# A mixture-of-experts kernel: raw weight slices called for earlier, and operand stores and reloads split into seven transfers each

**Profiler page.** The page is one execution under the profiler, slowest core; times in us unless marked ns, Lnnn a source line. Parts: engine busy times, 40 slices in busy tenths (PEclk is TensorE's granted clock), DMA queues, the critical chain, the costliest instruction groups (busy, mean ns, idle before and its releaser), DMA issues.

```text
span 2187.5 us, 27766 instructions
## 1 busy us (share of the span) xinstructions
PE 2168.6 (99%) x9528; PEld 1789.6 (82%) x9528; DVE 1451.0 (66%) x2373; ACT 1185.9 (54%) x2190; POOL 0.2 (0%) x4
## 2 busy tenths in 40 slices
PE   9999899999999999999999999999999999999999
PEld 6888788888888888888888888888888888888887
DVE  8877466676677656766666667665776666765557
ACT  6656455555555555554555555555555455555554
POOL 0000000000000000000000000000000000000000
PEclk9999999999999999999999999999999999999999
DMA  5444743475344733483446634483257435572200
GB/s 215 172 177 176 278 172 140 182 248 216 153 174 163 292 131 122 167 297 157 171 180 219 258 120 170 167 296 151 108 192 275 178 153 192 184 283 91 100 30 39
DMA packets 65789, 393.21 MB, mean 180 GB/s; under 512 B 7472, under 2 KB 7472, under 8 KB 52784
## 3 DMA queue, kind: packets, MB, share of 16 engines
q1 hardware_dynamic: 65504, 390.92, 47.5%
q10 hardware_dynamic: 144, 0.52, 0.1%
HBM read 263.49 MB, written 130.02 MB: 180 GB/s over the span
## 4 chain that ended last, share of the span: by engine, by line
PE 96%; DMA 1%; DVE 1%; ACT 1%; issue 0%; SPq 0%; DVEq 0%; ACTq 0%
PE gu_ps L322 21%; PE gu_ps L324 20%; PE gu_ps L323 20%; PE down_ps L331 12%; PE down_ps L333 12%; PE down_ps L332 12%; DMA stage<-w 1%; ACT xop L431 0%; DVE w_lo L502 0%; ACT h L495 0%; ACT gu_ps L461 0%; DVE stage L502 0%; DVE h_lo L502 0%; DVE u L578 0%; DVE h L620 0%
## 5 line engine op out<-in xcount | busy, mean ns | idle before, releaser
L322 PE MATMUL gu_ps<-xop,w_hi 128*128 128x512 f32 x2016 | 786.7, 390 | 12.5 <-DVE u L606 8.6
L324 PE MATMUL gu_ps<-xop,w_hi 128*128 128x512 f32 x2016 | 784.9, 389 | 0.0
L323 PE MATMUL gu_ps<-xop,w_lo 128*128 128x512 f32 x2016 | 784.8, 389 | 0.0
L606 DVE TENSOR_TENSOR u<-p_sb,gu_ps 128x512 f32<-128x512 f32 x288 | 198.1, 688 | 647.5 <-PE gu_ps L324 646.9
L495 ACT ACTIVATE h<-gu_ps 128x512 f32<-128x512 f32 x288 | 172.3, 598 | 549.0 <-PE gu_ps L324 549.0
L322 PEld LDWEIGHTS gu_ps<-xop,w_hi 128*128 128x128 f32 x2016 | 378.8, 188 | 97.6 <-DVE u L606 9.2
L331 PE MATMUL down_ps<-h_hi,w_hi 128*128 128x512 f32 x1152 | 448.6, 389 | 1.4 <-DVE work L589 0.7
L333 PE MATMUL down_ps<-h_lo,w_hi 128*128 128x512 f32 x1152 | 448.5, 389 | 0.0
L332 PE MATMUL down_ps<-h_hi,w_lo 128*128 128x512 f32 x1152 | 448.4, 389 | 0.0
L324 PEld LDWEIGHTS gu_ps<-xop,w_hi 128*128 128x128 f32 x2016 | 378.8, 188 | 78.9
L323 PEld LDWEIGHTS gu_ps<-xop,w_lo 128*128 128x128 f32 x2016 | 379.0, 188 | 77.7
(11 more groups left out here) (34 smaller groups left out, 526.0 us busy)
## 6 DMA issues: line engine op xcount, KB each, us to landing
xop<-x_scratch SPq DMA_DIRECT2D x32, 3584.0 KB, 13.5
w_scratch<-split SPq DMA_DIRECT2D x128, 576.0 KB, 3.1
w_hi<-w_scratch SPq DMA_DIRECT2D x64, 576.0 KB, 5.2
w_lo<-w_scratch SPq DMA_DIRECT2D x64, 576.0 KB, 7.0
acc_scratch<-out_acc SPq DMA_DIRECT2D x32, 1024.0 KB, 4.9
out_acc<-acc_scratch SPq DMA_DIRECT2D x32, 1024.0 KB
stage<-w SPq DMA_DIRECT2D x72, 384.0 KB, 5.4
x_scratch<-xop SPq DMA_DIRECT2D x4, 3584.0 KB, 13.2
```

Of the source, the lines that this page charges most:

```text
L322: nc.tensor.matmul(out, w_hi[:, s, c], xop[:, x, b, 0], start=first, stop=False, skip_group_check=True)
L323: nc.tensor.matmul(out, w_lo[:, s, c], xop[:, x, b, 0], start=False, stop=False, skip_group_check=True)
L324: return nc.tensor.matmul(out, w_hi[:, s, c], xop[:, x, b, 1], start=False, stop=True, skip_group_check=True)
L606: nc.vector.tensor_tensor(u2[:, n % 2], p7_sb[:], gu_ps[:, BY, :], ALU.add).then_inc(u2_done, 1)
```

**Starting point.**

| | before |
|---|---|
| median of 3 runs | 2188.96 us (2188.58 to 2190.08) |
| the profiled execution, its time | 2189.35 us |
| its span in the trace | 2187.5 us |
| TensorE (PE) busy | 2168.6 us, 99% |
| VectorE (DVE) busy | 1451.0 us, 66% |
| ScalarE (ACT) busy | 1185.9 us, 54% |
| bytes moved | 393.21 MB, mean 180 GB/s |
| reload of the operands, `xop<-x_scratch` | 32 times 3584 KB |
| store of the operands, `x_scratch<-xop` | 4 times 3584 KB |
| raw slices, `stage<-w` | 72 times 384 KB |

**Computes.**

```python
def reference(x, fside_Bx8_0, condB_sharedgateprob, Wg, Wu, Wd, Sg, Su, Sd):
    ...
    g = jnp.einsum('bsd,edf->ebsf', h, Wg)
    u = jnp.einsum('bsd,edf->ebsf', h, Wu)
    expert_outs = jnp.einsum('ebsf,efd->ebsd', jax.nn.silu(g) * u, Wd)
    expert_output = jnp.einsum('be,ebsd->bsd', gating_probs, expert_outs)
    shared = jnp.einsum('bsf,fd->bsd', jax.nn.silu(h @ Sg) * (h @ Su), Sd)
    sg = shared_gate_prob[:, :, None]
    return (1.0 - sg) * expert_output + sg * shared
...
    x = x + _L0_cond_ref(x, ...)
```

**Change tried.**

1. A table `raw_loads` says at which unit of SyncE's loop each raw slice is called for: the unit after the one in which the last part of the slice two before it, which has the same place in `stage`, is made. Before, it was called for one unit ahead of its sums. It now also stands ahead of the other transfers of that unit.
2. The store of a group's operands is seven transfers of 512 KB, one for each operand. For the first group all seven are called for where the one was; for the others one stands in each of the units 0 to 6 of the group, where the one stood in unit 2.
3. The reload for the next group is seven transfers of 512 KB, one in each of the units 1 to 7 of the group, where the one stood in unit 1. TensorE waits for all seven at the start of a group, as it waited for the one.

```diff
--- before.py
+++ after.py
@@ -84,7 +84,7 @@
         gu_ps = ctx.enter_context(nc.psum_tensor("gu_ps", [P, 4, TB], F32))
         down_ps = ctx.enter_context(nc.psum_tensor("down_ps", [P, 2, K, TB], F32))
 
-        x_scratch = nc.dram_tensor("x_scratch", [NP, P, NX * 2 * TB], F32, kind="Internal").ap()
+        x_scratch = nc.dram_tensor("x_scratch", [NP, P, NX, 2 * TB], F32, kind="Internal").ap()
         w_scratch = nc.dram_tensor("w_scratch", [NF, 2, P, NOPER * P], F32, kind="Internal").ap()
         x_copy = nc.dram_tensor("x_copy", [NP - 2, 2, P, K, TB], F32, kind="Internal").ap()
         acc_scratch = nc.dram_tensor("acc_scratch", [NP, P, 2 * K * TB], F32, kind="Internal").ap()
@@ -166,6 +166,7 @@
                     ((), (), (), (T3,), (T1,), (T2, B11), (T4, B21), (B22,)))
         LO_STEPS = (((), (), (), (), (T3,), (T1,), (T2, B11, B21), (T4, B22)),
                     ((), (), (), (T3,), (T1,), (T2,), (T4, B11), (B21, B22)))
+        LO_ORDER = [sum(steps, ()) for steps in LO_STEPS]
 
         HI_FIRST = (B11, T3, T1, T2, B21, T4, B22)
         LO_FIRST = (B11, T3, T2, B21, T1, T4, B22)
@@ -191,6 +192,12 @@
         for k in range(NF, NE * NF):
             for what, n in zip(("sum", "hi", "lo"), prep_units(k)):
                 prepared[what, n] = k
+
+
+        raw_loads = {}
+        for k in range(NF, NE * NF):
+            n = NF - 1 + k - NF if k < NF + 2 else prep_units(k - 2)[2] + 1
+            raw_loads.setdefault(n, []).append(k)
 
         @block.sync
         def _(sp):
@@ -207,7 +214,7 @@
 
             def load_whole(g):
                 sp.wait_ge(p_done[3], (g - 1) * NF)
-                sp.wait_ge(x_stored[g % 2], 16)
+                sp.wait_ge(x_stored[g % 2], NX * 16)
                 sp.wait_ge(tokens_copied, 64)
                 for o, t, k in ((NX, 1, 0), (B22, 1, 1), (B11, 0, 0), (B21, 0, 1)):
                     sp.dma_start(whole(g, o), x_copy[g - 2, t][:, k]).then_inc(tokens_landed, 16)
@@ -237,14 +244,14 @@
                     sp.wait_ge(slot_landed[s], 32 * (e - 1))
                 sp.dma_start(w_scratch[s, 1], split[:, 1].bitcast(F32)).then_inc(split_lo_stored, 16)
 
-            def store_x(g):
-                sp.wait_ge(xlo_done, NX * (g + 1))
-                sp.dma_start(x_scratch[g], xop[:, g % 2].rearrange("p o h n -> p (o h n)").bitcast(F32)).then_inc(x_stored[g % 2], 16)
-
-            def load_x(g):
+            def store_x(g, o):
+                sp.wait_ge(xlo_done, lo_count(g, o))
+                sp.dma_start(x_scratch[g, :, o], xop[:, g % 2, o].rearrange("p h n -> p (h n)").bitcast(F32)).then_inc(x_stored[g % 2], 16)
+
+            def load_x(g, o):
                 sp.wait_ge(p_done[3], (g - 1) * NF)
-                sp.wait_ge(x_stored[g % 2], 32)
-                sp.dma_start(xop[:, g % 2].rearrange("p o h n -> p (o h n)").bitcast(F32), x_scratch[g % NP]).then_inc(x_landed[g % 2], 16)
+                sp.wait_ge(x_stored[g % 2], 2 * NX * 16)
+                sp.dma_start(xop[:, g % 2, o].rearrange("p h n -> p (h n)").bitcast(F32), x_scratch[g % NP, :, o]).then_inc(x_landed[g % 2], 16)
 
             def store_acc(g):
                 sp.wait_ge(acc_done[0], g + 1)
@@ -273,16 +280,19 @@
                 if n + 3 < NF:
                     load_raw(n + 3)
                 if n == 1:
-                    store_x(0)
+                    for o in LO_FIRST:
+                        store_x(0, o)
                 if n == 2:
                     for j in range(2 * (NP - 2)):
                         sp.dma_start(x_copy[j // 2, j % 2], x_dram[j + 4]).then_inc(tokens_copied, 16)
+                for k in raw_loads.get(n, ()):
+                    load_raw(k)
                 if 1 <= g < NP - 1 and f == 0:
                     load_whole(g + 1)
-                if 1 <= g < NP and f == 2:
-                    store_x(g)
-                if ("sum", n + 1) in prepared:
-                    load_raw(prepared["sum", n + 1])
+                if 1 <= g < NP:
+
+                    for o in LO_ORDER[g > 1][f:f + 1]:
+                        store_x(g, o)
                 if ("hi", n - 1) in prepared:
                     store_split_hi(prepared["hi", n - 1])
                 if ("lo", n - 1) in prepared:
@@ -290,8 +300,9 @@
                 k = n + NF - 3 if n >= 3 else -1
                 if k >= 0 and (n - 3) // NF % NP == NP - 1 and ((n - 3) // NF // NP + 1) < NE:
                     load_slot(((n - 3) // NF // NP + 1) * NF + (n - 3) % NF)
-                if f == 1 and NP <= g + 1 < NG:
-                    load_x(g + 1)
+                if NP <= g + 1 < NG and f >= 1:
+
+                    load_x(g + 1, f - 1)
                 if f == 3 and 1 <= g <= NG - NP:
                     store_acc(g - 1)
                 if f == 3 and NG - NP < g <= NG:
@@ -357,7 +368,7 @@
                     elif g % NP == 0:
                         pe.wait_ge(slot_landed[f], 32 * e)
                     if f == 0 and g >= NP:
-                        pe.wait_ge(x_landed[g % 2], 16 * ((g - NP) // 2 + 1))
+                        pe.wait_ge(x_landed[g % 2], NX * 16 * ((g - NP) // 2 + 1))
                     token_wait(n, B11)
                     if n > 0:
                         pe.wait_ge(s1_done, n)
```

**Estimate beforehand.** The prediction took TensorE to bound the kernel nearly everywhere: 2189.0 us less 7.7 us of stall and 2.2 us of low clock makes 2179.1, with 0 to 3 us allowed for a tighter end; it predicted 2179.2 us, range 2177.0 to 2184.0.

**After the run.** Slower: a run takes 1.8% more time than it did.

| | before | after |
|---|---|---|
| median | 2188.77 us (4 runs, 2187.78 to 2190.08) | 2228.0 us (4 runs, 2222.31 to 2230.6) |
| ratio to before, 95% interval | | 1.0176 (1.0163 to 1.0189) |
| span in the trace | 2187.5 us | 2227.0 us |
| mean granted TensorE clock in the trace | 0.998 | 0.991 |

The change makes the kernel slower by 1.8%, 39 us. The page of the kernel after: its busy times; the most waiting group of matmuls; the transfers, with count, KB and median us to landing.

A forecast was written before the change was run, and what follows sets the result against it.

The forecast's parts named there:

- a gain of 9.9 us: Fourth token group: the 7.7 us TensorE stall and 2.2 us lost at the low clock after it should both go.
- TensorE bounds the kernel: Nearly everywhere; a transfer matters only where TensorE ends up waiting for it, which the trace shows in one place.
- one wait can be won: Fourth token group: raw slice issued one unit earlier lands near 207 us, before VectorE wants it, removing TensorE's 7.71 us idle.
- both parts: Fourth token group: issuing the raw slice one unit earlier, and putting only 512 KB of each large transfer around it.
- the tighter end: Last unit of a group: seventh operand slice called for, in a pass's last group behind two weight reloads; 0 to 3 us.
- The strongest way to the other side: Seventh slice misses the group start in all eight passes, 2 us each, 16 us, 2195 us; slower overall given 0.06.
- earlier issue brings nothing: Outside the fourth group's wait: raw slices already come in time, so issuing them earlier gains nothing; bytes stay the same.

**Why the prediction was wrong.**

The prediction had a gain of 9.9 us and a small cost, and forecast 2179.2 us. The kernel took 2228.0 us, 1.8% more than before. The gain was right, the cost was not 0 to 3 us but 48.6 us.

**The main cause.** In the last group of each of the first eight passes the weights of the next pass are reloaded, and the DMA engines are already in use for most of the time. The change moved the operand reload for the next pass, which was called for in unit 1 of this group, into its units 1 to 7, so that the last slices came in among the weight reloads, and at seven of the eight pass ends it called for two more raw weight slices there. From 470 us to the end of the second pass at 500.7 us the DMA engines went from a share of 0.85 and 299 GB/s to 1.02 and 394 GB/s, full. TensorE waits for the seventh slice at the start of each pass, 33.2 us in all. With nothing else changed but the seven reloads of that one group called for together in its unit 1, the kernel took 2179.4 us instead of 2228.0.

**Right: TensorE bounds the kernel, and one wait can be won.** In the fourth group a raw slice stood behind 7168 KB of operands and took 23 us, TensorE stood idle for 7.7 us, and 2.2 us more went at the low clock. With the raw slices called for by the new table alone the kernel took 2179.3 us, 9.7 us under the 2189.0 us before (predicted: 9.9). The page "DMA: Bandwidth & Descriptors" of the Trainium skill, section "Two DMAs through the same engine are not ordered", says that within one queue of one DMA engine the descriptors, the pieces of a transfer, start in order, but that a later one may be done before the write of an earlier one is. The traces are in line with it on both counts: issued 1.8 us earlier, ahead of the operands, the slice landed in 3.4 us instead of 23.1, and with the operand slice called for first in its unit a weight reload issued 2.1 us behind it landed 0.4 us before it.

**Not seen: each part does this alone.** The prediction put the gain down to both parts. With the stores and reloads split and the raw slices called for as before, the wait was gone too. As either part was enough, the other had nothing left to win there, and the splitting and spreading brought the cost.

**The step that failed: the price of the tighter end.** The prediction saw that the seventh slice is called for in the last unit of a group, behind two weight reloads, and allowed 0 to 3 us in all. It took its price from the median landing of a weight reload, 7.0 us, against a unit of 7.5 us. A median over the whole kernel says little about its busiest stretch: there the seventh slice took 8.8 to 14.4 us, 10.8 at the end of the second pass, and it was issued only 6.5 to 7.1 us before TensorE was ready for it. So it was late at every pass end. What fills it is seen in the order of issue. SyncE reaches the last but one unit only when VectorE has made a low part (3 us into the unit), and then eight transfers, 4.4 MB, go out in 5.1 us. At 420 GB/s they take 10.5 us. The first of them, a raw slice, was issued only 12.2 us before TensorE needed the last (at 500.75 us), and itself took 6.3 us to land against 3.4 us in a quiet stretch, so some 3 us of work already stood ahead. A sum of bytes over the stretch, in place of a latency, would have warned: before, 299 GB/s went through the 30.7 us up to the pass end, 9.2 MB; at 420 GB/s it holds 12.9 MB. Five operand slices (2.6 MB) and the two raw slices (0.8 MB, the first issued at 467.2, just ahead of the stretch) bring the 9.2 to 12.6 MB, which leaves less than 1 us of slack for whatever is issued last. (12.1 MB had gone through by 500.7 us, and the rest came after.) The sum warns but doesn't price the wait: without the two raw slices it leaves 2.6 us of slack, and TensorE still waited 1.8 us at this pass end. The page "DMA: Bandwidth & Descriptors" of the Trainium skill, section "Where 436 GB/s comes from", puts the ceiling of the fabric at 435 GB/s and the share of one core in the memory, which it takes to bind such transfers, at about 358. These traces, with one core at work, go by the first: 417 and 418 GB/s in the two full stretches from 488.5 to 504.4 us, and 394 over the 30.7 us.

**The strongest way to the other side was the right one, and too cheap.** The prediction named it: the seventh slice misses the start in all eight passes, 2 us of waiting and low clock each, 2195 us. The waits were 1.8 to 7.7 us, 4.1 us in the mean. Against the kernel with the seven reloads together in unit 1 (span 2177.6 us), the span of 2227.0 us is 49.4 us longer: 33.2 us are idle time, and 16.2 us are left for the low clock behind it (an estimate from the granted clock after the seven waits that it followed gives 15 us).

**Also wrong: "earlier issue brings nothing" elsewhere.** It did something, in the wrong place. With only two raw slices per pass called for in the pass that follows, as before, the kernel took 2199.9 us instead of 2228.0. With them the waits were 33.2 us in the traces and without them 16.7 us. At the seven pass ends that have them the waits were 2.4 us longer in the mean, near the 1.9 us that their 0.79 MB take at 420 GB/s; at the eighth, which has none in either kernel, the wait was no longer (1.81 against 2.39 us). The rest is the clock: with the shorter waits it fell once at the pass ends, with the longer ones after seven of eight. Such a raw slice is wanted more than ten units later, so no earlier call was needed.

**Shown and not shown.** Shown by a run each: that timing and not the form of the transfers matters (with the raw slices early and all operands of a group called for in unit 1, 4 KB rows give 2179.4 us and 28 KB rows 2179.3), that only the last group of a pass matters, and what the two raw slices cost. Shown in part: with each operand slice called for ahead of the other transfers of its unit the kernel took 2189.1 us instead of 2228.0, but the slice was then also issued 3 us sooner before the pass end (10.1 us in place of 7.1, second pass) and took longer to land (13.2 us in place of 10.8), so that order and time of issue aren't told apart. Not tried: why the first pass end has the longest wait in every trace with spread reloads. The operand stores of the first pass also lie in this group (the last at 239.79 us), which could explain it, but no run took them away alone.

**What to carry to other kernels.**

A transfer spread "evenly" over a phase is only even by count: look at each stretch's DMA share and GB/s first, and add up the bytes that will be in it, because a late stretch at 0.85 has no room for what an earlier one at 0.45 could take. Price a transfer by its landing in the stretch where it will stand, not by its median over the kernel, and call for what has a fixed deadline earlier than what has units of slack. When two parts of a change can each remove the same wait, try them apart, since the second has nothing left to win and may cost, as the splitting and spreading did here: 2228.0 us with both, 2179.3 with the early raw slices alone.

**What the runs showed of the hardware.**

A wait of TensorE at a pass end costs more than itself once the granted clock falls after it. In the kernel after, around the wait of 3.82 us that ended at 504.57 us (us; busy us and count of PE, PEld, DVE, ACT and POOL; clock, DMA share, GB/s), with four starts of matmuls behind them:

```profile
498.00:500.00 2.00, 2.00 (x11) 1.65 (x10) 1.93 (x4) 0.65 (x2) 0.00 (x0) 1.00 1.03 422
500.00:502.00 2.00, 0.76 (x4) 0.29 (x2) 1.74 (x3) 0.60 (x1) 0.00 (x0) 1.00 1.02 409
...
504.00:506.00 2.00, 1.43 (x5) 1.23 (x6) 0.00 (x0) 0.47 (x1) 0.00 (x0) 0.86 0.59 236
506.00:508.00 2.00, 2.00 (x6) 1.53 (x5) 0.00 (x0) 0.10 (x1) 0.00 (x0) 0.50 0.04 16
```
```profile
506.51 0.63 PE L333 MATMUL gu_ps<-xop,w_hi 128*128 128x512 f32 x1
506.94 0.63 PE L334 MATMUL gu_ps<-xop,w_lo 128*128 128x512 f32 x1
...
509.67 0.40 PE L333 MATMUL gu_ps<-xop,w_hi 128*128 128x512 f32 x1
509.90 0.39 PE L334 MATMUL gu_ps<-xop,w_lo 128*128 128x512 f32 x1
```

At the granted clock of 0.50, which is 1.2 GHz, one matmul starts 0.43 us after the other, where it is 0.23 us at the full 2.4 GHz. Seven of the eight waits of that trace were followed by such a stretch, those of 2.90 to 7.73 us; the one of 1.81 us wasn't. In the traces of the kernels with parts of the change altered the waits of 3.11, 4.18, 5.00 and 5.13 us were, and those of 1.01 to 2.44 us weren't. So taking 2.4 us off each of seven waits won more than that: with the two raw slices moved out of the pass ends, 16.5 us of idle time went and 28 us of kernel time.
